# Routed rows kept by lower and higher expert, read by counts held in registers

### Which function is being tuned?

```python
h = jnp.einsum('bsi,bio->bso', x, W[id]) + b[id][:, None, :]
xf = h.reshape(-1, 256)                              # 1024 tokens
y = swiglu(xf, sw1, sw2, sw3)                        # shared, 352 wide
scores = softmax(xf @ gate_w)                        # 8 experts
weights, indices = top_k(scores, 2)
cw = zeros((N, 8)).at[arange(N)[:, None], indices].add(weights)
for e in range(8):
    y = y + cw[:, e:e+1] * swiglu(xf, rw1[e], rw2[e], rw3[e])   # 176 wide
out = x + y.reshape(4, 256, 256)
```

### Which lines change?

Each token's two rows are kept by the order of their experts and not by choice: the row from the lower of its two experts in the first half of the DRAM tensor, the one from the higher expert in the second half. VectorE works out which choice comes in which half (`comes`), and the two weights in the same order (`weight`). It also works out `landings`: for each of the four scatter buffers how many scatters hold rows, once over the tiles of experts 0 to 6 (`tiles_to[E - 1]`) and once over all tiles with rows (`tiles_to[E]`). SyncE loads these numbers into registers and waits on the scatters by them, reads the lower experts' rows after the first wait and the higher ones' after the second, all eight reads on its own queue. The diagonal matrices, their matmuls and ScalarE's copies of the last sums are gone. VectorE first weighs all lower rows onto `x`, then the higher ones, and adds the shared expert's sum of each unit at the end (that of unit (0, 0) early, as before). The gated values and the scatter buffers get memory of their own, and the softmax's last steps move into the loop over the tiles. The number of tiles stays 23. The diff, cut to its core (declarations of semaphores are left out):

```diff
@@ -78,8 +77,8 @@
         at_row = y_area[:, 1024:2048].bitcast(FP16).rearrange("p (n r) -> p n r", r=P)
-        gt = [y_area[:, 2048 + i * F:2048 + (i + 1) * F] for i in range(2)]
-        y_sb = [y_area[:, 2560 + i * D:2560 + (i + 1) * D] for i in range(NBY)]
+        gt = [sb(f"gt{i}", [P, F])[:, :] for i in range(2)]
+        y_sb = [sb(f"y_sb{i}", [P, D])[:, :] for i in range(NBY)]
         y_tok = y_area[:, :].rearrange("p (b i d) -> p b i d", b=B, i=TOPK)
@@ -88,10 +87,6 @@
         gated = sb("gated", [P, NSH, TOK])
-        late_units = [(b, j) for b in range(BH, B) for j in range(JS) if (b, j) != (B - 1, 0)]
-        diagonal = {(b, j): [sb(f"diagonal{b}{j}{i}", [P, P]) for i in range(TOPK)] for b, j in late_units}
@@ -132,7 +127,14 @@
         tile_no = sb("tile_no", [P, NWORD * PER_WORD], I32)
-        choice_and_token = sb("choice_and_token", [P, TOPK * NT], I32)
+        token_no = sb("token_no", [P, NT], I32)
+        comes = sb("comes", [P, 2, TOPK, NT])
+        comes_rows = comes[:, :, :, :].rearrange("p r i t -> p (r i) t")
+        row_and_token = sb("row_and_token", [P, TOPK * NT], I32)
+        less_buffer = sb("less_buffer", [1, NBY])
+        landings = sb("landings", [1, 2, NBY], I32)
         row_no = sb("row_no", [P, P], FP16)
@@ -172,7 +174,10 @@
         exp_inv = sb("exp_inv", [P, NT])
-        weight = sb("weight", [P, NT, TOPK])
+        ordered = sb("ordered", [P, NT, 2, TOPK])
+        exp_ordered = sb("exp_ordered", [P, NT, 2])
+        weight = sb("weight", [P, NT, 2])
@@ -213,7 +217,7 @@
         scattered = [sem(f"scattered{i}") for i in range(NBY)]
-        y_in = [sem(f"y_in{b}") for b in range(B)]
+        y_in = [[sem(f"y_in{r}{b}") for b in range(B)] for r in range(2)]
         out_stored = sem("out_stored")
@@ -301,11 +305,7 @@
-        y_by_choice = y_dram.rearrange("(i b p j) d -> i b p (j d)", i=TOPK, b=B, j=JS)
-        def read_rows(queue, i):
-            for b in range(B):
-                queue.dma_start(y_tok[:, b, i, :], y_by_choice[i, b]).then_inc(y_in[b], 16)
+        y_by_order = y_dram.rearrange("(r b p j) d -> r b p (j d)", r=2, b=B, j=JS)
@@ -350,17 +350,26 @@
+            sp.wait_ge(landings_ready, 2)
+            for r in range(2):
+                _, landed = nc.values_load_multi_w_load_instructions(
+                    landings[0:1, r, :], engines=(mybir.EngineType.SP,), min_val=2 * 16,
+                    max_val=16 * len(range(0, NTILE, NBY)))
+                for i in range(NBY):
+                    sp.wait_ge(scattered[i], landed[i])
+                for b in range(B):
+                    sp.dma_start(y_tok[:, b, r, :], y_by_order[r, b]).then_inc(y_in[r][b], 16)
+            for b in range(B - 1):
+                sp.wait_ge(out_ready, max(b + 1, JS * b))
+                sp.dma_start(out_tiled[b], x_sb[:, b].rearrange("p j d -> p (j d)")).then_inc(out_stored, 16)
+            for j in range(JS):
+                sp.wait_ge(out_ready, JS * (B - 1) - 1 + j)
+                sp.dma_start(out_tiled[B - 1][:, j * D:(j + 1) * D], x_sb[:, B - 1, j, :]).then_inc(out_stored, 16)
             for i in range(NBY):
                 sp.wait_ge(scattered[i], 16 * len(range(i, NTILE, NBY)))
-            read_rows(sp, 0)
-            for b in range(BH):
-                sp.wait_ge(out_ready, JS * (b + 1))
-                sp.dma_start(out_tiled[b], x_sb[:, b].rearrange("p j d -> p (j d)")).then_inc(out_stored, 16)
-            for b in range(BH, B - 1):
-                sp.wait_ge(late_out_ready, JS * (b - BH + 1))
-                sp.dma_start(out_tiled[b], x_sb[:, b].rearrange("p j d -> p (j d)")).then_inc(out_stored, 16)
-            sp.wait_ge(out_ready, JS * BH + 1)
-            sp.dma_start(out_tiled[B - 1][:, 0:D], x_sb[:, B - 1, 0, :]).then_inc(out_stored, 16)
             sp.wait_ge(out_stored, 16 * (B - 1 + JS))
@@ -382,8 +391,7 @@
             nc.gpsimd.iota(tile_no[:, :], pattern=[[1, NWORD * PER_WORD]], base=1, channel_multiplier=0)
-            nc.gpsimd.iota(choice_and_token[:, :], pattern=[[TOK, TOPK], [S, B], [1, JS]], base=-PAD,
-                           channel_multiplier=JS)
+            nc.gpsimd.iota(token_no[:, :], pattern=[[S, B], [1, JS]], base=-PAD, channel_multiplier=JS)
             pool.wait_ge(consts_ready, 3)
@@ -539,19 +547,12 @@
                     w2_hi_of(s - 1)
-            for i in range(NBY):
-                act.wait_ge(scattered[i], 16 * len(range(i, NTILE, NBY)))
-            read_rows(act, 1)
-            for n, (b, j) in enumerate(late_units):
-                act.wait_ge(weighed_ready, n + 1)
-                nc.scalar.copy(x_sb[:, b, j, :], y_acc[b][j]).then_inc(late_out_ready, 1)
-            act.wait_ge(late_out_ready, len(late_units))
-            act.dma_start(out_tiled[B - 1][:, D:2 * D], x_sb[:, B - 1, 1, :]).then_inc(out_stored, 16)
         @block.vector
...
                 nc.vector.memset(place_of[:, :, j:j + 1], float(E ** j))
+            for i in range(NBY):
+                nc.vector.memset(less_buffer[:, i:i + 1], float(NBY - 1 - i))
             nc.vector.memset(both[:, NT, :], 0.0)
@@ -648,7 +649,7 @@
                     ready = nc.vector.tensor_scalar(at_row[:, n, :], row_no[:, :], slot_row[:, n // NT, n % NT:n % NT + 1],
-                                                    choice_and_token[:, n:n + 1], ALU.is_equal, ALU.mult)
+                                                    row_and_token[:, n:n + 1], ALU.is_equal, ALU.mult)
                 ready.then_inc(at_row_ready, 1)
@@ -722,7 +723,18 @@
+            nc.vector.tensor_tensor(landings[:, :, :], tiles_to[0:1, E - 1:E + 1].unsqueeze(2).to_broadcast([1, 2, NBY]),
+                                    less_buffer[:, :].unsqueeze(1).to_broadcast([1, 2, NBY]), ALU.add) \
+                .then_inc(landings_ready, 1)
             shared_gate(0)
+            for these, first, second in ((slice(1, 3), 0, 1), (slice(0, 4, 3), 1, 0)):
+                nc.vector.tensor_tensor(
+                    comes_rows[:, these, :], index8[:, :, first].unsqueeze(1).to_broadcast([P, 2, NT]),
+                    index8[:, :, second].unsqueeze(1).to_broadcast([P, 2, NT]), ALU.is_gt).then_inc(ordering, 1)
+            dve.wait_ge(landings_ready, 1)
+            nc.vector.tensor_scalar(landings[:, :, :], landings[:, :, :], 2, 4, ALU.logical_shift_right,
+                                    ALU.logical_shift_left).then_inc(landings_ready, 1)
             all_slots = [P, TOPK, NT, E]
@@ -731,20 +743,17 @@
             step("slot by tiles", nc.vector.tensor_tensor(slot_tiled[:, :, :], slot_shift[:, :, :], slot[:, :, :], ALU.add))
-            dve.wait_ge(expd_ready, 1)
-            nc.vector.tensor_reduce(exp_sum[:, :], expd[:, :, 0:E], AX.X, ALU.add).then_inc(weighing, 1)
+            dve.wait_ge(ordering, 2)
+            nc.vector.scalar_tensor_tensor(
+                out=row_and_token[:, :].rearrange("p (i t) -> p i t", i=TOPK), in0=comes[:, 1, :, :], scalar=float(TOK),
+                in1=token_no[:, :].unsqueeze(1).to_broadcast([P, TOPK, NT]), op0=ALU.mult, op1=ALU.add).then_inc(ordering, 1)
             after("slot by tiles")
...
             step("tile", nc.vector.tensor_scalar(slot_tile[:, :, :], slot_tiled[:, :, :], 7, None, ALU.logical_shift_right))
-            dve.wait_ge(weighing, 1)
-            nc.vector.reciprocal(exp_inv[:, :], exp_sum[:, :]).then_inc(weighing, 1)
             shared_gate(1)
             after("row")
+            dve.wait_ge(ordering, 3)
             at_row_of(0, 4)
-            dve.wait_ge(weighing, 2)
-            nc.vector.tensor_tensor(weight[:, :, :], expd[:, :, E:],
-                                    exp_inv[:, :].unsqueeze(2).to_broadcast([P, NT, TOPK]), ALU.mult) \
-                .then_inc(weighing, 1)
             at_row_of(4, 8)
@@ -786,10 +794,19 @@
-            def diagonals_of(b, j):
-                for i in range(TOPK):
-                    nc.vector.tensor_scalar(diagonal[b, j][i][:, :], ident[:, :], weight[:, JS * b + j, i:i + 1],
-                                            None, ALU.mult).then_inc(diagonal_ready, 1)
+            def weights():
+                dve.wait_ge(expd_ready, 1)
+                nc.vector.tensor_reduce(exp_sum[:, :], expd[:, :, 0:E], AX.X, ALU.add).then_inc(weighing, 1)
+                nc.vector.tensor_tensor(
+                    ordered[:, :, :, :], expd[:, :, E:].unsqueeze(2).to_broadcast([P, NT, 2, TOPK]),
+                    comes[:, :, :, :].rearrange("p r i t -> p t r i"), ALU.mult).then_inc(weighing, 1)
+                dve.wait_ge(weighing, 2)
+                nc.vector.reciprocal(exp_inv[:, :], exp_sum[:, :]).then_inc(weighing, 1)
+                nc.vector.tensor_reduce(exp_ordered[:, :, :], ordered[:, :, :, :], AX.X, ALU.add).then_inc(weighing, 1)
+                dve.wait_ge(weighing, 4)
+                nc.vector.tensor_tensor(weight[:, :, :], exp_ordered[:, :, :],
+                                        exp_inv[:, :].unsqueeze(2).to_broadcast([P, NT, 2]), ALU.mult) \
```

(84 more changed lines are left out.)

### What did one profiled run look like?

The page is one execution under the profiler, slowest core; times in us unless marked ns, Lnnn a source line. Parts: engine busy times, 40 slices in busy tenths (PEclk is TensorE's granted clock), DMA queues, the critical chain, the costliest instruction groups (busy, mean ns, idle before and its releaser), DMA issues.

```text
span 110.3 us, 2215 instructions
## 1 busy us (share of the span) xinstructions
PE 103.6 (94%) x617; PEld 88.3 (80%) x617; DVE 65.0 (59%) x217; ACT 52.3 (47%) x132; POOL 46.4 (42%) x64
## 2 busy tenths in 40 slices
PE   6997999999999958999999999999999999999990
PEld 4685888767888725777999999999999997888870
DVE  1324666799992392789776775767456444124830
ACT  4045577598942204655677635465655644100021
POOL 5280088889786300016434543355345346700000
PEclk9999999999999999999999999999999999999999
DMA  2789999998988446533233333321111120029935
GB/s 76 222 275 310 323 363 355 372 386 248 271 255 255 179 123 179 157 117 109 95 113 98 121 106 125 111 85 51 40 61 41 63 85 0 0 45 368 400 143 190
DMA packets 16737, 19.08 MB, mean 173 GB/s; under 512 B 2338, under 2 KB 13718, under 8 KB 16726
## 3 DMA queue, kind: packets, MB, share of 16 engines
q1 hardware_dynamic: 13158, 12.49, 36.1%
q0 software_dynamic: 1984, 4.46, 11.6%
q10 hardware_dynamic: 1584, 1.99, 5.2%
HBM read 12.64 MB, written 7.21 MB: 180 GB/s over the span
## 4 chain that ended last, share of the span: by engine, by line
PE 64%; POOL 14%; issue 8%; DMA 7%; ACT 2%; ACTq 1%; DVE 1%; SPq 0%; POOLq 0%
PE bank L854 50%; POOL rows_by_expert L399 12%; PE bank L1022 5%; PE bank L987 5%; PE bank L866 3%; DMA h_area<-in_L_cond_b_dram 3%; DMA rows_by_expert<-h_area,slot 2%; DMA h_area<-rows_by_expert 2%; POOL sh_area L406 2%; ACT hT_area L445 1%; PE bank L841 1%; PE bank L951 1%; SPq L342 0%; PE bank L881 0%; DVE hT_area L564 0%
## 5 line engine op out<-in xcount | busy, mean ns | idle before, releaser
L419 POOL DMA_INDIRECT _out_by_choice_and_token<-y_area,dest x23 | 23.1, 1006 | 36.4 <-issue 12.9
L854 PE MATMUL bank<-w_all,hsT_hi 128*128 x72 | 21.6, 342 | 0.0
L399 POOL DMA_INDIRECT rows_by_expert<-h_area,slot x16 | 16.0, 1000 | 10.0 <-DVE slot L641 6.3
L854 PE MATMUL bank<-hT_area,sh_area 128*128 128x512 f32 (+1 forms) x72 | 17.1, 395 | 0.0
L854 PEld LDWEIGHTS bank<-hT_area,sh_area 128*128 128x128 f32 (+1 forms) x72 | 12.8, 179 | 3.6
L769 DVE TENSOR_TENSOR y_area<-y_area,bank 128x176 f32<-128x176 f32 x23 | 7.7, 336 | 9.1 <-ACT y_area L514 9.1
L854 PEld LDWEIGHTS bank<-w_all,hsT_hi 128*128 128x128 f32 x72 | 13.0, 188 | 0.0
L514 ACT ACTIVATE y_area<-bank 128x176 f32<-128x176 f32 x23 | 7.3, 317 | 9.6 <-PE bank L854 9.5
L559 DVE TENSOR_TENSOR hsT_lo<-bank,hsT_hi 128x256 fp32r<-128x256 f32 x18 | 7.6, 423 | 6.7 <-ACT hsT_hi L510 6.7
L854 PE MATMUL bank<-w_all,hsT_lo 128*128 x36 | 11.5, 320 | 0.0
L854 PE MATMUL bank<-raw,gT_f 88*128 x44 | 11.3, 378 | 0.0
(11 more groups left out here) (130 smaller groups left out, 201.0 us busy)
## 6 DMA issues: line engine op xcount, KB each, us to landing
h_area<-rows_by_expert SPq DMA_DIRECT2D x23, 128.0 KB, 2.1
raw<-in_L_ffn_rw_dram SPq DMA_DIRECT2D x16, 176.0 KB, 4.7
raw<-in_L_ffn_rw_dram SPq DMA_DIRECT2D x2, 704.0 KB
rows_by_expert<-x_area SPq DMA_DIRECT2D x8, 128.0 KB
y_area<-_out_by_choice_and_token SPq DMA_DIRECT2D x4, 256.0 KB, 4.6
y_area<-_out_by_choice_and_token ACTq DMA_DIRECT2D x4, 256.0 KB, 5.1
out_dram<-x_area SPq DMA_DIRECT2D x3, 256.0 KB, 3.2
sh_raw<-in_L_ffn_sw_dram SPq DMA_DIRECT2D x2, 352.0 KB, 4.7
```

The lines of the kernel that those rows point to most:

```text
L399: nc.gpsimd.indirect_dma_start(out=rows_dram, out_offset=bass.IndirectOffsetOnAxis(ap=slot[:, i, t:t + 1], axis=0), in_=h_sb[:, t, :], in_ ...
L419: nc.gpsimd.indirect_dma_start(out=y_dram, out_offset=bass.IndirectOffsetOnAxis(ap=dest[:, j:j + 1], axis=0), in_=y_sb[j % NBY], in_offset ...
L854: last = nc.tensor.matmul(dst, w, v, start=start and n == 0, stop=stop and n == len(operands) - 1)
```

### How long did it take before?

| | before |
|---|---|
| median of 3 runs | 113.31 us (112.91 to 114.01) |
| the profiled execution's own time | 111.96 us |
| its span in the profile | 110.3 us |
| PE busy | 103.6 us, 94% |
| VectorE (DVE) busy | 65.0 us, 59% |
| ScalarE (ACT) busy | 52.3 us, 47% |
| GpSimd (POOL) busy | 46.4 us, 42% |
| TensorE clock granted | 0.998 of full speed |
| chain that ended last | PE 64%, POOL 14%, issue 8%, DMA 7% |

### Did it help?

The kernel now needs 3.5% less time.

| | before | after |
|---|---|---|
| median | 112.72 us (10 runs, 112.04 to 114.65) | 109.06 us (10 runs, 108.11 to 111.42) |
| ratio | | 0.9654, 95% interval 0.9602 to 0.9705 |
| span of the profiled execution | 110.3 us | 106.8 us |
| PE / DVE / ACT / POOL busy | 103.6 / 65.0 / 52.3 / 46.4 us | 100.0 / 68.7 / 51.1 / 49.9 us |

The account below looks back on a forecast made before the run. The prediction took TensorE, then a tail, as the bound: work ending at 103.7 us plus the store's 2.2 gives a span of 105.9, 4.4 less; 113.31 less 4.4 gives 108.9 us, range 107.8 to 110.6.

Parts of the forecast that it names:

- The end on both engines: Tail: VectorE ends about 103.5 us, TensorE's seven units at 103.1 plus an addition at 103.7, against 108.11 before.
- The store's 2.2 us: End of the kernel: the store behind the last work keeps its 2.2 us (110.3 less 108.11).
- Two sums in it: Tail: VectorE's lower rows weighed to 96.1, higher ones to about 103.5; TensorE's 103.1 and an addition of 0.42 give 103.7.
- about 103.5: Tail: when VectorE finishes weighing the higher rows, with seven additions, after the lower rows to 96.1 us.
- I count 0: Dispatch: added routing operations, some 0.5 us, sit in VectorE waits covered by GpSimd's dispatch, so they cost 0.
- About 91.1: Late tiles: reads of the higher experts' rows are issued about 91.1 us, and both sets are in by 96.
- earlier ones: Late tiles: reads of the lower experts' rows are issued earlier than the higher ones' 91.1 us; both in by 96.
- The 4.4 us: Whole kernel: span falls to 105.9 us, 4.4 us less, taken off 113.31 to give 108.9 us.

### Why was the prediction right?

**The main cause.** The tail, from the start of the shared expert's products behind the tiles to the end of the span, shrank from 16.5 to 12.0 us, because two things came together: the routed rows are read while the last tiles run, and with them in, VectorE can do all the weighing beside TensorE's shared-expert products, so that TensorE has nothing behind them. Before, warming matmuls and the diagonal products came behind them, with ScalarE's last copy at the end (108.11):

```profile
104.17 0.83 PE L841 MATMUL bank<-const-bfloat16-1.0 128*128 128x256 bf16 x6
104.84 2.86 PE L854 MATMUL bank<-y_area,diagonal 128*128 128x256 f32 x12
```

Neither half does it alone. With the change's weighing but reads only after all 23 tiles, the tail was 18.7 us and the kernel took 115.62 us (ratio to the kernel before 1.0259, a part of it a lower granted clock). With the kernel before and early reads alone it was 16.6 us and the ratio 0.9987 (0.9901 to 1.0073). With both it is 12.0, in two profiles. Why the reads could go out early: only 19 of the 23 tiles hold rows, and the wait now counts those alone.

**The end on both engines was right.** The forecast gave TensorE 9.31 us for seven units of the shared expert's down projection and one addition of 0.42 behind it; it took 9.25 and 0.42. From its start to the end of the span that makes 105.9 - 93.79 = 12.1 us; measured 12.0. VectorE was forecast 0.2 us ahead and was 0.7 ahead: with 3.5 us of TensorE's work left out of the tail, the end came only 0.7 us sooner. The store's 2.2 us stayed: 104.54 to 106.8.

**Two sums in it don't come out, and one was lucky.** VectorE was to have its lower rows weighed at 96.1 and to be done "about 103.5". Eight more weighings at 0.41 and seven additions at 0.42 make 6.2 us, and so 102.3. With TensorE's work cut down, VectorE took 5.75 us for them (98.72 to 104.47; two of the additions are one instruction of 0.69). The 1.2 us too many stood in for a wait that the forecast had left out, the 1.15 us for the first higher rows. And 103.1 with an addition of 0.42 is 103.5, not 103.7.

**Nothing gained ahead of the tail, and 0.5 us lost.** The step that failed is "I count 0" for the added routing operations, said to be hidden beneath GpSimd's dispatch (the indirect DMAs that send the tokens' rows into rooms by expert). They are not: with them the dispatch took longer. From the first to the last dispatch issue the kernel before took 35.91 - 13.87 = 22.04 us, and 22.19 with only the counts added. With the changed order of VectorE's operations it took 37.00 - 14.46 = 22.54, and 22.53 to 22.56 in all five other profiles of kernels with that order. One of its DMAs, 1.89 us long and not 1.26, makes up the difference. Here it is in the kernel after, with VectorE's operations beside it:

```profile
31.02 1.87 DVE L651 TENSOR_SCALAR y_area<-row_no,slot_row,row_and_token 128x128 f16<-128x128 f16 x8
...
32.80 0.53 DVE L762 TENSOR_TENSOR at_tile<-tile_no,slot_tile 128x368 f16<-128x368 int32 x1
```

```profile
32.28 1.89 POOL L407 DMA_INDIRECT rows_by_expert<-h_area,slot  x1 [0.30 <-issue]
```

and in the kernel before:

```profile
31.71 0.53 DVE L753 TENSOR_TENSOR at_tile<-tile_no,slot_tile 128x368 f16<-128x368 int32 x1
```

```profile
31.82 1.26 POOL L399 DMA_INDIRECT rows_by_expert<-h_area,slot  x1 [0.30 <-issue]
```

In both it ends 0.84 us after the comparison that fills `at_tile` (34.17 after 33.33, 33.08 after 32.24), and the comparison now starts 0.52 us behind it, where before it started 0.11 us ahead. In all eight profiles this DMA ends 0.82 to 0.85 us after the comparison. That moving the comparison back would return the 0.5 us wasn't tried. The dispatch is on the chain of waits, so the whole loop of tiles moves. The other 0.6 us by which the first profile after starts its dispatch later (14.46 against 13.87) is not the change's: the same kernel started it at 13.67 in its second profile.

**The higher rows came later than forecast, without effect.** "About 91.1" for their reads, 2.3 us behind the scatter of tile 18, the last with rows, assumed that reading the lower rows disturbs nothing. They went out at 95.36, 5.6 us behind that scatter, and 3.7 and 5.5 us behind it in the two other profiles with early reads of the lower rows. Without these early reads it was 2.5 us in all three profiles. Those reads held up the very scatter that the second set waits for. It cost nothing that shows: VectorE waited 1.15 us, yet was still done 0.7 us ahead of TensorE, and in the kernel's second profile, where it waited for no rows, the tail was 12.0 us again.

**The split into lower and higher experts** was in the forecast only as "earlier ones". With the lower rows' reads made to wait, like the higher ones', for all tiles that hold rows, the tail was 13.3 and 12.7 us; beside the changed kernel on one chip the ratio to before was 0.9722 against 0.9589, and at a granted clock of 0.996 and more the spans were 0.7 us apart. Of the 4.5 us about 1 is the split's; its exact size is open, since the intervals touch and few runs stand behind them.

**Why 3.7 us and not 4.4.** That 108.9 was hit within 0.2 us is in part luck. The 4.4 us were taken from 113.31, the median of three runs; the ten runs before gave 112.72, and 4.4 less is 108.3. So a starting point 0.6 us too high made up for a gain put 0.7 us too high. The median moved by 3.66 us. The profiles say 4.5 in the tail, less what is lost ahead of it. The two medians also hold executions that differ in TensorE's granted clock, which the forecast left out. On one chip, at a granted clock of 0.996 and more, the spans were 110.4 to 111.6 us before (seven runs, median 111.1) and 105.6 to 106.8 after (three runs, median 106.6): 4.5 apart, so that the 0.5 us lost doesn't show in so few runs. At 0.985 and less they were 112.1 to 113.4 before (4 of 11 runs) and 107.4 to 110.1 after (3 of 6). In the first timing 8 of 13 runs of the changed kernel had a granted clock of 0.98 to 0.984, with spans of 107.3 to 109.8. That the change itself makes such runs more frequent isn't shown.

### What carries over to other kernels?

When a kernel must be built for the most that its data can need, and the chip knows how much is real, let the consumers wait by that number; but first see whether the engine that ends last would be free sooner. Here early data was worth nothing until the last engine's own work had been moved to one that idled, and that move made the tail 2.2 us longer without the early data. A reader that starts early on the same DMA engines can hold up the writer for which the next reader waits, and small operations off the critical path need not be free when they run beside GpSimd's DMA issues: here they went with 0.5 us.

### What did the runs show of the hardware that was not expected?

**VectorE can stop GpSimd's indirect DMA.** A scatter's issue takes 0.98 us. The one that starts 0.13 us after VectorE's weighings took 3.97 us, and ended at 97.69, 0.85 us after the eight weighings had ended at 96.84. The second profile of the changed kernel has ten weighings in a row, from 94.26 to 98.29:

```profile
94.39 4.76 POOL L427 DMA_INDIRECT _out_by_choice_and_token<-y_sb,dest  x1 [0.91 <-ACT y_sb L536]
```

It ends at 99.15, 0.86 us after them. In a kernel that reads no rows before all tiles with rows have landed, a scatter begun at 95.09, 0.02 us ahead of weighings, took its usual 0.98:

```profile
95.09 0.98 POOL L427 DMA_INDIRECT _out_by_choice_and_token<-y_sb,dest  x1 [0.38 <-issue]
```

But a scatter isn't always held to the end of a run of weighings. In the second profile of that same kernel VectorE weighs eight times without a break from 96.18 to 99.45, and two scatters fall into it:

```profile
96.22 0.98 POOL L427 DMA_INDIRECT _out_by_choice_and_token<-y_sb,dest  x1 [0.38 <-issue]
97.51 1.22 POOL L427 DMA_INDIRECT _out_by_choice_and_token<-y_sb,dest  x1 [0.30 <-issue]
```

The first, 0.04 us behind the start, took its usual time, and the second ended at 98.73, 0.24 us late and in the midst of the weighings. What lets a scatter in between two of them isn't known.

The weighings read two operands in SBUF. The Trainium skill, "SBUF — State Buffer", section "Who interferes with whom", says that such an instruction contends with a GpSimd instruction that reads SBUF, and that issue order decides who blocks. The trace agrees with the first, 3.97 against 0.98 us. It agrees with the second only in part: 0.02 us ahead of the weighings a scatter was free and 0.13 us behind it was held, but 0.04 us behind another was free. The Trainium skill also infers there that descriptor generation is spared by `tensor_tensor`; the dispatch of 1.89 us, which ends 0.84 us behind one, speaks against that (though a row of `tensor_scalar` operations ran beside it first). In the tail this cost no time, as the blocked scatters moved no rows.

**Two DMA queues need not share evenly.** With the lower rows' reads under way, tile 18's rows waited from 91 to 94 us in one profile; in the second profile of the changed kernel the scatters' queue moved 0.06 MB from 91 to 92 us and 0.11 MB from 92 to 93, beside the reads. The Trainium skill's page "DMA: Bandwidth & Descriptors", section "Queues, rings and completion order", says that each DMA engine goes round the queues packet by packet. The second profile looks like that, the first doesn't. A third, of the kernel with less work for TensorE, was like the first: with the reads under way the scatters' queue moved one packet from 92 to 94 us, and 0.13 MB from 94 to 96. What tells them apart wasn't found.

**TensorE's clock falls in some executions where the first tiles' rows are awaited.** Stretches from 43 to 46 us of the changed kernel's two profiles (stretch; busy us of PE, PEld, DVE, ACT and POOL with instructions; granted clock, DMA share, GB/s), the first and then the second:

```profile
43.00:46.00 3.00, 3.00 (x14) 2.02 (x14) 1.14 (x2) 1.06 (x4) 0.00 (x0) 1.00 0.76 216
```

```profile
43.00:46.00 3.00, 3.00 (x8) 1.85 (x7) 1.14 (x2) 0.69 (x2) 0.00 (x0) 0.53 0.61 177
```

In the second the clock is near its lower level, 1.2 GHz, and 8 matmuls get done where the first did 14. Ahead of it TensorE had waited 1.43 us for the first tile's rows; in the first profile it had waited 1.68 us at the same place and the clock stayed at 2.4 GHz. So the wait alone doesn't decide it. Five of the eight profiles of this study have the dip, after waits of 1.43 to 1.76 us; the three without it had waited 1.12, 1.55 and 1.68 us.
